# Reads of the squares moved from SyncE's queue to ScalarE's, with two input loads and three weight loads placed later

**Profile.** The page is one execution under the profiler, slowest core; times in us unless marked ns, Lnnn a source line. Parts: engine busy times, 40 slices in busy tenths (PEclk is TensorE's granted clock), DMA queues, the critical chain, the costliest instruction groups (busy, mean ns, idle before and its releaser), DMA issues.

```text
span 3532.9 us, 40194 instructions
## 1 busy us (share of the span) xinstructions
PE 3047.2 (86%) x12864; PEld 2442.4 (69%) x12864; DVE 2034.6 (58%) x2581; ACT 1485.8 (42%) x2126; POOL 1929.0 (55%) x1130
## 2 busy tenths in 40 slices
PE   6889898898988888889888888879888898888986
PEld 5667676676766767767676776767667676676775
DVE  5665655656556565655646556465564655656552
ACT  4443434434344343433534434344343443434342
POOL 4564645646456464655646556365464655646554
PEclk9999999999999999999999999999999999999998
DMA  6767677686676777777677676776767767676675
GB/s 226 234 195 237 195 189 246 183 248 197 196 244 177 236 218 206 214 196 234 205 220 209 198 232 193 241 200 199 243 183 234 222 171 247 197 230 203 189 214 169
DMA packets 265782, 747.99 MB, mean 212 GB/s; under 512 B 18720, under 2 KB 18720, under 8 KB 257312
## 3 DMA queue, kind: packets, MB, share of 16 engines
q1 hardware_dynamic: 265488, 745.61, 71.1%
q10 hardware_dynamic: 144, 0.01, 0.0%
HBM read 437.27 MB, written 308.28 MB: 211 GB/s over the span
## 4 chain that ended last, share of the span: by engine, by line
PE 33%; DMA 29%; SPq 9%; POOL 9%; DVE 8%; issue 6%; ACT 5%; DVEq 0%; POOLq 0%; ACTq 0%
DMA turned<-squares_dram 27%; PE ring L762 14%; PE attended L762 10%; PE bank L762 9%; POOL turned L405 7%; SPq L293 5%; DVE blocks L612 3%; ACT turned_hi L491 3%; SPq L333 2%; POOL x_in L394 2%; DMA out_dram<-rows 2%; DVE neg_max L604 1%; SPq L329 1%; DVE k_lo L629 1%; ACT k_hi L478 1%
## 5 line engine op out<-in xcount | busy, mean ns | idle before, releaser
L405 POOL TENSOR_TENSOR turned<-turned,turned_hi 128x1024 fp32r<-128x1024 f32 x512 | 1223.9, 2422 | 489.7 <-ACT turned_hi L491 489.4
L399 POOL TENSOR_SCALAR probs<-probs,row_scale 128x1024 f32<-128x1024 f32 x512 | 575.9, 1126 | 1071.6 <-DVE row_scale L608 1068.6
L485 ACT ACTIVATE probs<-bank,neg_max 128x1024 f32<-128x1024 f32 x512 | 571.7, 1117 | 1212.4 <-DVE neg_max L604 1212.2
L762 PE MATMUL ring<-y_hi,w_now 128*128 128x512 f32 x3072 | 998.5, 400 | 89.6 <-DMA w_now<-w_split_dram 80.2
L762 PEld LDWEIGHTS ring<-y_hi,w_now 128*128 128x128 f32 x3072 | 595.1, 194 | 225.5 <-DMA w_now<-w_split_dram 81.6
L491 ACT ACTIVATE turned_hi<-turned 128x1024 fp32r<-128x1024 f32 x512 | 519.9, 1052 | 529.8 <-DMA turned<-squares_dram 526.9
L604 DVE TENSOR_REDUCE neg_max<-bank 128x1 f32<-128x1024 f32 x512 | 616.1, 1220 | 215.0 <-PE bank L762 198.3
L612 DVE STREAM_TRANSPOSE blocks<-probs 128x1024 f32<-128x1024 f32 x512 | 632.4, 1236 | 26.7 <-DMA squares_dram<-blocks 18.4
L762 PE MATMUL ring<-y_lo,w_now 128*128 128x512 f32 x1536 | 611.7, 398 | 0.0
L762 PE MATMUL attended<-turned_hi,v_hi 128*128 128x512 f32 x1024 | 428.0, 418 | 193.8 <-POOL turned L405 115.8
L762 PE MATMUL bank<-k_hi,q_hi 128*128 128x512 f32 x1024 | 423.1, 413 | 109.0 <-ACT probs L485 104.1
(11 more groups left out here) (57 smaller groups left out, 2905.6 us busy)
## 6 DMA issues: line engine op xcount, KB each, us to landing
squares_dram<-blocks SPq DMA_DIRECT2D x512, 512.0 KB, 6.1
turned<-squares_dram SPq DMA_DIRECT2D x256, 1024.0 KB, 10.6
w_now<-w_split_dram SPq DMA_DIRECT2D x62, 1536.0 KB, 12.0
x_in<-x_dram SPq DMA_DIRECT2D x64, 512.0 KB, 10.0
rows<-x_dram SPq DMA_DIRECT2D x128, 256.0 KB, 4.0
out_dram<-rows SPq DMA_DIRECT2D x128, 256.0 KB, 5.7
w_split_dram<-w_now SPq DMA_DIRECT2D x2, 1536.0 KB, 8.9
blocks<-w_qkv_dram SPq DMA_DIRECT2D x2, 768.0 KB, 8.1
```

The source lines that it names most:

```text
L399: pool.tensor_scalar(probs[:, t, :], probs[:, t, :], row_scale[:, t:t + 1], 1.0, ALU.mult, ALU.mult).then_inc(probs_ready, 1)
L405: pool.tensor_tensor(turned[:, :, pair, :], turned[:, :, pair, :].bitcast(F32), turned_hi[:, :, pair, :].bitcast(F32), ALU.subtract).then_ ...
L485: act.activation(probs[:, t, :], scores_of(t), ACT.Exp, bias=neg_max[:, t:t + 1], accum_out=row_sum[:, t:t + 1]).then_inc(exp_ready, 1)
L762: done = nc.tensor.matmul(psum, left, right, start=(m == 0), stop=(m == final))
```

**Timings so far.**

| | before |
|---|---|
| time, median of 3 runs | 3554.51 us (3551.95 to 3555.31) |
| the profiled execution's own time | 3534.67 us |
| its span | 3532.9 us |
| TensorE matmuls busy | 3047.2 us, 86% |
| VectorE busy | 2034.6 us, 58% |
| GpSimd busy | 1929.0 us, 55% |
| ScalarE busy | 1485.8 us, 42% |
| DMA, mean | 212 GB/s |

**Computes.**

```python
y = (x - mean) / jnp.sqrt(var + EPS)
y = y * gn_weight[None, :, None, None] + gn_bias[None, :, None, None]
y = y.reshape(b, c, s).transpose(0, 2, 1)
qkv = y @ qkv_w.T + qkv_b
q, k, v = jnp.split(qkv, 3, axis=-1)
...
attn = jnp.einsum('bhqd,bhkd->bhqk', q, k) * scale
attn = jax.nn.softmax(attn, axis=-1)
o = jnp.einsum('bhqk,bhkd->bhqd', attn, v)
o = o.transpose(0, 2, 1, 3).reshape(b, s, c)
o = o @ out_w.T + out_b
o = o.transpose(0, 2, 1).reshape(b, c, h, w)
return x + o
```

**Patch.** The two reads of a unit are issued by ScalarE, at the beginning of a step (ahead of the first exponential) and after the second exponential. With them SyncE loses its waits for the product. SyncE issues the blocks' writes of a unit as soon as they are ready, loads two of the four parts of the next x at the start of a batch and the other two behind the first such write, and the weights of the heads called 3, 4 and 5 behind the write of their step and no longer ahead of it.

```diff
-            def load_turned(i, n):
-                tiles = slice(i * TILES, (i + 1) * TILES)
-                sp.dma_start(
-                    turned[:, :, tiles, :].rearrange("p a c n -> p a (c n)").bitcast(F32),
-                    squares[n % 4, :, :, i * HALF:(i + 1) * HALF],
-                ).then_inc(turned_landed[i][n % 2], DMA_DONE)
...
-                    for c in range(CC):
-                        sp.dma_start(x_in[:, c, :], x[b + 1, c * P:(c + 1) * P, :]).then_inc(x_loaded[c], DMA_DONE)
+                    load_x(0)
+                    load_x(1)
...
-                    if n < UNITS or not last:
-                        sp.wait_ge(blocks_saved[n % 2], saved_by(b, n))
-                        sp.sem_inc(sp_turn, 1)
-                        sp.wait_ge(attend_done, PAIRS * (UNITS * b + n - 1) + 2)
-                        load_turned(0, n)
-                        sp.wait_ge(attend_done, PAIRS * (UNITS * b + n))
-                        load_turned(1, n)
+                    if n + AHEAD < UNITS or not last:
+                        sp.wait_ge(blocks_ready, TILES * UNITS * b + TILES * (n + AHEAD + 1))
+                        save_blocks(n + AHEAD)
+                    if n == 1 and not last:
+                        load_x(2)
+                        load_x(3)
                     if n == 1:
                         load_weights(3, place.count(("vt", 1, 1)))
                     if n in (3, 5) and not last:
                         load_weights((n + 5) // 2, place.count(("vt", (n + 1) // 2, 1)))
-                    if n + AHEAD < UNITS or not last:
-                        sp.wait_ge(blocks_ready, TILES * UNITS * b + TILES * (n + AHEAD + 1))
-                        save_blocks(n + AHEAD)
...
+            def load_turned(b, i, n):
+                act.wait_ge(blocks_saved[n % 2], saved_by(b, n))
+                act.sem_inc(act_turn, 1)
+                if n > 0:
+                    act.wait_ge(attend_done, PAIRS * (UNITS * b + n - 1) + 2 * (i + 1))
+                tiles = slice(i * TILES, (i + 1) * TILES)
+                act.dma_start(
+                    turned[:, :, tiles, :].rearrange("p a c n -> p a (c n)").bitcast(F32),
+                    squares[n % 4, :, :, i * HALF:(i + 1) * HALF],
+                ).then_inc(turned_landed[i][n % 2], DMA_DONE)
...
+                    if attends:
+                        load_turned(b, 0, s)
                     if scored:
                         exponential(ahead, 0)
                         exponential(ahead, 1)
+                    if attends:
+                        load_turned(b, 1, s)
                     o_part(b, s - 1)
```

More of the change, by code:

```diff
@@ L201, in attention_program @@
         pool_turn = sem("pool_turn")
-        sp_turn = sem("sp_turn")
+        act_turn = sem("act_turn")
         staged = [blocks[:, :, :, :].rearrange("p g c n -> p (g c n)")[:, 0:PIECE],
@@ L296, in save_blocks @@
                     ).then_inc(blocks_saved[n % 2], DMA_DONE)
-            def load_turned(i, n):
-                tiles = slice(i * TILES, (i + 1) * TILES)
-                sp.dma_start(
-                    turned[:, :, tiles, :].rearrange("p a c n -> p a (c n)").bitcast(F32),
-                    squares[n % 4, :, :, i * HALF:(i + 1) * HALF],
-                ).then_inc(turned_landed[i][n % 2], DMA_DONE)
             sp.wait_ge(blocks_ready, TILES)
             save_blocks(0)
-            sp.wait_ge(blocks_saved[0], SAVED)
-            load_turned(0, 0)
-            load_turned(1, 0)
             for n in (1, 2):
@@ L324, in batch, with load_x @@
                 place = batch_place(b, last)
+                def load_x(c):
+                    sp.dma_start(x_in[:, c, :], x[b + 1, c * P:(c + 1) * P, :]).then_inc(x_loaded[c], DMA_DONE)
                 load_weights(2, START_N + BATCH_N * b)
@@ L514, in _ @@
                 high(FIRST, result)
+            load_turned(0, 0, 0)
+            load_turned(0, 1, 0)
             for i in range(PAIRS):
```

**After the run.** The edit saved 5.3% of the run time.

The changed kernel takes 3362.52 us (3362.3 to 3370.49), against 3554.51 us (3551.95 to 3555.31): a ratio of 0.9469, with an interval of 0.9446 to 0.9491, so 192 us or 5.3% less. The predicted 3395 us was 32 us too high; its range held the time. The two profiled executions lie closer together than the medians: spans of 3532.9 and 3368.7 us, 164 us apart. What follows accounts for those 164 us, batch by batch; the other 28 us are the distance of each profiled execution from its own median.

A forecast was written before the change was run, and what follows sets the result against it. TensorE bounds the kernel only in part, late reads of the squares setting most of its idle time. Five plain stretches and the normalisation at 2 us each, less 2 us issue, give 10 us a batch, 160 us: 3395 us, between 3320 and 3490.

The forecast's parts named there:

- the reads are what sets the idle time: Late reads of the squares, queued behind writes and loads, set most of TensorE's 28 us idle in a 217.7 us batch.
- hold up `k_hi` and with it `k_lo`: ScalarE, waiting in order for the read to land, also delays `k_hi`, and with it `k_lo` and the rest.
- the first read goes 5 us earlier and the second 2 us: Issued when its buffer is free, the first read goes some 5 us earlier, the second some 2 us earlier.
- The size, 160 us: Total gain forecast over the whole kernel: 10 us a batch, 160 us in all.
- 2 us off each of the five plain stretches: Each of the five plain stretches, where TensorE idles over 3 us, was to get 2 us shorter.
- The stretch of the normalisation: Stretch whose GpSimd work begins after the read's landing; 2 us were to come off it.
- Up to 2.2 us for each: ScalarE pays up to 2.2 us per read issue, but at the first would be waiting for the maximum anyway.
- 2 us for issue on ScalarE that isn't hidden: Deduction of 2 us a batch for read issues on ScalarE not covered by its waiting.
- the wait for the weights at the boundary may lengthen: At the batch boundary, early reads share the engines with the weights and may lengthen the 4.8 us wait for them.
- none off: The batch boundary stretch was to gain nothing, as early reads share the engines with the weights there.
- have a unit of slack and bring nothing: The moved x and weight loads have a unit of slack and were to bring no gain.
- The way to the other side: Reads beside writes land later, VectorE waits, ScalarE's issue delays `o_hi`; 1 us lost a stretch gives 3670 us; slower: 0.06.

**Why the prediction was right in its direction and its cause, and where it missed.**

The main cause is the moment at which the reads of the squares are issued. With the reads left on SyncE's queue and nothing changed but their place in its order, to where their buffer comes free, the kernel took 3349 us against 3547 us before (3341 us with x and the weights moved as well). So the order of issue is enough by itself. With the reads on ScalarE's queue but the first read held back until the writes were issued, in five of eight steps, it took 3679 us with the other loads moved and 3588 us with them in their old place. In each of four pairs that differ in the start of the reads, the early start is 198 to 365 us faster; in each of four pairs that differ in the queue, the queue makes 22 to 41 us, ScalarE's being the slower in three of them (the two late starts on ScalarE's queue are late in five steps only).

**That the reads are what sets the idle time: right.** TensorE waited 193.4 us for parts of `turned` before and 102.3 us after. The read went from 27% to 14% of the chain that ended last. The prediction also had ScalarE, which waits in order for the landing, hold up `k_hi` and with it `k_lo`: TensorE's waits for `k_lo` went from 75.9 to 1.2 us.

**That the first read goes 5 us earlier and the second 2 us: right in the stretch compared, and not in all.** Against the start of `o_hi`, ScalarE's copy of a unit's finished product, they moved by 5.4 and 2.0 us there. By medians the first read of a unit starts 5.0 to 8.8 us earlier in seven of eight steps and 2.9 us later in the one that reads unit 5.

**The size, 160 us: a little short, and its nearness is in part luck.** It is 192 us by the medians and 164 us by the profiled executions, whose batches went from 217.7 to 206.9 us, 10.8 us where 10 were forecast. But the 10 us were to come off the idle time, and only 7.1 us did (27.7 to 20.6 us a batch). The other 3.7 us are matmuls that took less time, 190.1 to 186.3 us a batch, for which the sum had no term.

The terms came out otherwise than they were put. "2 us off each of the five plain stretches" was mis-sized: measured from one unit's product to the next, they changed by +0.5 (units 1 to 2), -3.0 (2 to 3), +0.6 (4 to 5), -1.7 (5 to 6) and -4.8 us (6 to 7). From 4 to 5 there was nothing to take: TensorE had no idle time there before, and the read that ends it is the one that already went out early. The stretch of the normalisation (3 to 4) gave 2.9 us, not 2. A stretch gives what its own next limit leaves: from 2 to 3 there is no idle TensorE left, and from 6 to 7 a mean of 0.1 us. In the latter the granted clock also rose from 0.95 to 1.00, the level of 2.4 GHz, where TensorE no longer paused: in one batch 134 matmuls had 31.66 us, 138 now have 29.95 us.

**What the issue costs ScalarE: mis-sized.** "Up to 2.2 us for each" and "2 us for issue on ScalarE that isn't hidden" were read from SyncE's queue, where two reads behind four writes took 4.49 us. On ScalarE an issue took 0.53 us, and the first of each pair fell into its wait for the maximum. Nearly the same 0.53 us are seen on SyncE's queue when the read goes ahead of the writes, so the 2 us came with what had just been issued on the queue and not with the engine.

**That the wait for the weights at the boundary may lengthen: right, but given no price.** The term for that stretch was "none off"; from unit 0 to unit 1 it grew by 1.0 us, and TensorE's idle time in it from 6.7 to 8.6 us. The wait for these weights went from 80.2 to 136.5 us in all. They are issued behind the stores of the result and the loads of the residual rows, which now share the DMA engines with the early reads and take 7.6 and 6.2 us to land instead of 5.7 and 4.0 us.

**That the moved loads "have a unit of slack and bring nothing": this step failed as it was argued.** Beside early reads it holds: x and weights put back gave 3374 us with the reads on ScalarE's queue, against 3363 us, and 3349 against 3341 us with the reads early on SyncE's, with overlapping intervals in both. But with the reads left late on SyncE's queue the moved loads made the kernel 4.4% slower, 3706 us. The data have a unit of slack, as said; what was overlooked is that their place in the queue has none. A late read stood behind them: it was issued 2.3 us after the end of the writes, and what it brought was used 12 us after that.

**The way to the other side, that reads beside the writes make both land later and that ScalarE's issue delays `o_hi`: it occurred in part, and the gain outweighed it.** A write lands after 8.1 us instead of 6.1 us, and VectorE waits 66.8 us for writes instead of 18.4 us; a read does not land later (9.9 us, before 10.6 us). VectorE's waits for `o_hi`, now behind an issue of 0.53 us, went from 101.2 to 226.3 us. No run isolates what these waits cost. The price named for this way, 3670 us, is also too low for its own premise: 1 us in each of eight stretches of 16 batches is 128 us, some 3680 us.

**What a second queue is worth.** Two queues don't keep a less urgent transfer behind an urgent one. In the changed kernel x went out on SyncE's queue 0.9 us ahead of the second read of unit 2 on ScalarE's, and the weights 2.7 us behind it; the read was used 16.6 us after its issue. With all of them on one queue, the read first, it was 10.7 us. With two queues but x and the weights issued some 25 us before the read it was 10.1 us (a median over 14 batches). So in these runs it took both, a second queue and a large load on it at the same moment. The Trainium skill, "DMA: Bandwidth & Descriptors", section "Issuing engines are not separate DMA queues", says that transfers started by ScalarE, SyncE or GpSimd run on the same 16 DMA engines and interleave, and that several issuing engines save only the time of issue. By that rule the gain had to come from the order and not from a second path, and the runs agree: with x and the weights moved, early reads took 0.9411 of the time before on one queue and 0.9469 on two.

What stays open in part: the moved loads, beside early reads on ScalarE's queue, shift time between neighbouring stretches (units 1 to 2 take 24.5 us with them and 20.4 us without, 2 to 3 take 19.6 and 26.4 us) while a batch stays at 206.9 and 207.2 us. The traces suggest that the stretch pays in which a large load stands beside the second read. Without the moves one batch has the weights issued at 1187.23 on SyncE's queue and the second read of unit 3 at 1188.11 on ScalarE's, used 13.5 us later. No run isolates it.

**What to carry to other kernels.**

When a queue issues in one order, look up at what moment each transfer could go and at what moment it does; a transfer that refills a single buffer goes first, and what has a step of slack goes behind it. Try this order on the queue that is there before moving work to another engine's: here it gave the whole gain. A load with slack in its data can still cost time through what stands behind it in the queue.

**What had not been expected of the hardware.**

The time of an issue went with how recently something else had been issued on the same queue. With the early reads on SyncE's queue, a read of 1 MB took 1.95 us to issue where the writes had ended 0.1 us before, and 0.52 us where they had ended 1.4 us before:

```profile
1156.59 5.94 SPq L293 DMA_DIRECT2D squares_dram<-blocks  x4
1162.64 1.95 SPq L300 DMA_DIRECT2D turned<-squares_dram  x1
...
1247.27 3.42 SPq L293 DMA_DIRECT2D squares_dram<-blocks  x4
1252.09 0.52 SPq L300 DMA_DIRECT2D turned<-squares_dram  x1
```

On ScalarE's queue it is the same: 0.53 us for a read by itself, 1.95 us for one that followed another within 0.3 us. Some issues right behind others were short too, so nearness alone doesn't decide. But a long issue in a profile is no price of that engine: look at what was issued right ahead of it.

The two slowest kernels of this set also had lower granted clocks over their spans. With the loads moved and the reads late the clock was 0.917 (3706 us, reads on SyncE's queue) and 0.925 (3679 us, reads on ScalarE's), against 0.939 to 0.946 in seven runs of the kernel before on the same chip. The same 12864 matmuls were busy for 3098.4 us at 3706 us, for 3047.2 us before and for 2991.7 us in the changed kernel. So a part of what an added wait costs comes as slower matmuls, and a part of what a removed wait gives comes as quicker ones.
